# The bias of a relational graph layer: from a VectorE addition to a one-row TensorE matmul

## The chip, the cores and the metric

The kernel runs on one core of one Trainium2 chip. The metric is the device time of one execution in microseconds (us), measured for whole executions; three runs of the kernel before are at hand. One further view is the profile of one of these executions: every instruction of every engine with its start and its duration. The engines are TensorE (PE, with its weight loads listed apart as PEld), VectorE (DVE), ScalarE (ACT), GpSimd (POOL) and SyncE (SP), which issues most of the DMAs.

## What is computed

A graph of 3125 nodes with 256 features and 100,000 edges goes through one graph convolution and then four relational layers. Each relational layer multiplies the features by four relation matrices, gathers and sums the results over the edges, adds a product with a root matrix and a bias, normalises, scales, applies ELU and adds the residual. The change concerns the term `X @ root + bias`.

```python
def _rgcn_layer(X, W, root, bias, gamma, beta, src, dst, etype, inv_deg):
    h = jnp.einsum('ni,rio->rno', X, W)
    msg = h[etype, src] * inv_deg[:, None]
    agg = jax.ops.segment_sum(msg, dst, num_segments=X.shape[0])
    out = agg + X @ root + bias
    mu = jnp.mean(out, axis=-1, keepdims=True)
    var = jnp.mean(jnp.square(out - mu), axis=-1, keepdims=True)
    out = (out - mu) * jax.lax.rsqrt(var + EPS) * gamma + beta
    out = jax.nn.elu(out)
    return out + X
...
edge_index = jnp.stack([src, dst])
x = _layernorm(x + _L0_gnn_ref(x, L0_gnn_W, edge_index), axis=-1)
x = _layernorm(x + _L1_gnn_ref(x, L1_gnn_weights, L1_gnn_roots, L1_gnn_biases,
                               L1_gnn_ln_gamma, L1_gnn_ln_beta, edge_index, edge_type_4), axis=-1)
```

Everything is fp32; an fp32 matmul shows in the trace as two records.

## The kernel before, in words

The first 1250 us sort the edges by destination and build tables; they are untouched. Then come five passes, q = 0 to 4 (one for the convolution, four for the relational layers). The nodes are cut into NW = 25 windows of 128. The edges are cut into NT = 556 sparse tiles of 128 edges, ordered by window, so that a window has about 22 of them (`done_at[j]` is the tile with which window j is complete); the edges whose source lies in one of K = 8 often used chunks are treated as dense blocks instead.

Within a pass, for every sparse tile: GpSimd gathers 128 rows of a feature table (L590), VectorE (in pass 0 ScalarE) builds a 128 x 128 edge matrix (L1387), TensorE multiplies (L764) and VectorE adds the product to the window's sum in `acc` (L1408). Beside the tiles TensorE runs 32 dense matmuls per window (L741), and VectorE adds their sum (L1558). Edge matrices are made 12 tiles ahead. There are eight PSUM slots for the tile products, so TensorE can't be more than about six tiles ahead of VectorE's additions.

When a window is complete, VectorE and ScalarE normalise it while the tiles of the next window go on. The order is written out by hand, in tiles after `done_at[j]`:

- VectorE (`window_work`): statistics at 0 and 1, `inverse` (L1479) at 4 after ScalarE's square root (`window_sd`, L874), then centre, scale and `negative` at 5 to 7, `elu` at 10 after ScalarE's exponential (`window_exp`, L885), residual (L1505) at 11, and `root_added` (L1418) of the same window at 31 (27 in pass 0). As windows are about 22 tiles apart, place 31 of one window is place 9 of the next.
- TensorE (`window_work`): the transposes of the new features (L688) at 15, four products with the relation matrices (L696) from 19 on, and the two root products (`window_root`, L706) at 26 and 27, which in terms of the next window are its places 4 and 5. For the last window but one they all come after the last tile (place NT).
- ScalarE (`serve_messages`): one fixed sequence for each window: square root, exponential, the copy of the features, the copy of the transposes (L893), and the two halves of the relation products out of PSUM (`window_half_out`, L899), from where SyncE stores them (L509). For the last window the sequence is square root, the two halves of the window before, exponential, and so on. In pass 0 (`serve_first`) the same steps are put between the edge matrices.

The square root and the exponential need a table load each (ACT_TABLE_LOAD); the copies need none.

The root product shares its PSUM bank with the first half of the relation products, so `window_root` waits until that half is copied out. `root_added` adds the bias, which a DMA has spread over all 128 partitions, and writes the sum as the first content of the window's `acc` for the next pass. The semaphore `s_ev` tells that this is done; the next transposes, and TensorE, VectorE and SyncE at the start of the next pass, wait for it. At the end of a pass the gathers of the next one wait until the last window's features are stored.

Of the kernel before, what the change touches and what calls it, by code (L numbers as in the profile page):

```python
# [19 lines left out]
def build_program(nc, x, src, dst, etype, w0, weights, roots, biases, gammas, betas, out,  # L20
# [67 lines left out]
    with ctx:  # L88
# [45 lines left out]
        root_sb = sb("root_sb", [P, KT, D])  # L134
        bias_sb = sb("bias_sb", [P, D])
        gamma_sb = sb("gamma_sb", [P, D])
# [267 lines left out]
        def _(sp):  # L404
# [20 lines left out]
            def load_root(l):  # L425
                sp.dma_start(root_sb[:, :, :],
                             roots[bass.ds(l, 1), :, :].rearrange("l (k p) o -> p (l k) o", p=P)
                             ).then_inc(s_root, 16)
                sp.dma_start(bias_sb[:, :], biases[bass.ds(l, 1), :].to_broadcast([P, D])
                             ).then_inc(s_root, 16)  # L430

# [51 lines left out]
            for q in range(L + 1):  # L483
                if q > 0:
                    sp.wait_ge(s_hs, (q * NW + ONE0) * 16)
                    load_cache(q)

                    sp.wait_ge(s_hm, q * NW)
                    sp.wait_ge(s_ev, q * NW + ONE0)
                    if q < L:  # L490
                        load_weights(q)
                        load_root(q)
                    if q > 1:
                        load_affine(q - 1)
# [107 lines left out]
        def _(pe):  # L602
# [99 lines left out]
            def window_root(q, n, k):  # L702
                if k == 0:
                    pe.wait_ge(s_half_out, 2 * n + 1)
                    pe.wait_ge(s_root, (q + 1) * 32)
                mm = pe.matmul(root_ps[:, 0:D], xt[:, 0, k * P:(k + 1) * P], root_sb[:, k, :],  # L706
                               start=(k == 0), stop=(k == KT - 1))
                if k == KT - 1:
                    mm.then_inc(s_hm, 1)

# [135 lines left out]
        def _(act):  # L846
# [48 lines left out]
            def window_half_out(n, h):  # L895
                act.wait_ge(s_half, 2 * n + h + 1)
                if h == 0:
                    act.wait_ge(s_hs, (n + 1) * 16)
                act.copy(hout[:, 0, 2 * h * D:2 * (h + 1) * D], win_ps[h][:, :]  # L899
                         ).then_inc(s_half_out, 1)  # L900

            def final_sd(j):
                act.wait_ge(s_fin, j * NFIN + 4)
# [25 lines left out]

            def window_out(n):  # L930
                for h in range(2):
                    window_half_out(n, h)

            def serve_messages(q, last=False):
                for j in range(NW):
                    n = q * NW + j
                    v = window_at(mybir.EngineType.Activation, j)
                    window_sd(n)
                    if j == NW - 1 and not last:
                        window_out(n - 1)  # L940
                    window_exp(n - NW)
                    if last:
                        final_sd(j)
                    else:
                        window_features(n, v)
                        window_transposed(n)
                        if j != NW - 2:
                            window_out(n)

            def serve_first():  # L950
# [8 lines left out]
                for j in range(NW):  # L959
# [4 lines left out]
                    for h in range(2):  # L964
                        put(work, NT + BODY + 4 if j == NW - 2 else at0 + 18 + 2 * h,
                            lambda j=j, h=h: window_half_out(j, h))
                for t0 in range(0, NT, HALF):
                    tiles = range(t0, min(NT, t0 + HALF))
# [71 lines left out]
        def _(dve):  # L1040
# [373 lines left out]

            def root_added(n, v):
                dve.wait_ge(s_root, (n // NW + 1) * 32)
                dve.wait_ge(s_hm, n + 1)
                dve.tensor_tensor(cols(acc, v * D, D), root_ps[:, 0:D], bias_sb[:, :], ALU.add  # L1418
                                  ).then_inc(s_ev, 1)

            def first_work(n, v):
# [20 lines left out]
                def inverse():  # L1442
# [6 lines left out]

                return {0: scaled, 1: partial, 2: variance, 6: inverse,  # L1450
                        27: lambda: root_added(n, v)}

            def window_work(q, j, v):
# [56 lines left out]
                if q < L:  # L1510
                    work[31] = lambda: root_added(n, v)
                    return work
# [113 lines left out]
```

## Time and profile before

| what | value |
|---|---|
| median of 3 runs | 4919.57 us (4915.96 to 4919.82) |
| the profiled execution's own time | 4919.82 us |
| its span, first to last instruction | 4918.1 us |
| TensorE matmuls busy | 4442.8 us, 90% of the span |
| VectorE busy | 3605.9 us, 73% |
| ScalarE busy | 1385.4 us, 28% |
| GpSimd busy | 3118.8 us, 63% |
| the five passes | about 1255 to 4918 us |

The span is the time from the first to the last instruction in the profile; 1.7 us lie around it. Busy shares are averages over stages with different limits, so they say little by themselves; what bounds a stage is read from the idle time of its engines. TensorE's records are pipelined and overlap: the step from the start of one matmul to the start of the next tells its price, not the length of its record.

### The profile page before, as it was taken

What the parts mean: (1) busy time and instruction counts of PE and PEld (TensorE: products, weight loads), DVE (VectorE), ACT (ScalarE), POOL (GpSimd) and SP (SyncE); (2) the same over time, 40 slices, a digit from 0 to 9 for tenths busy, and PEclk for the clock granted to TensorE, in tenths of its full rate; (3) what the DMA queues carried; (4) which work ended last, traced back from release to release, by engine and by line L of the source; (5) the groups of instructions that cost most, each with busy time, mean ns of one, the idle gap of its engine ahead of it and who ended that gap; (6) DMA issues with size and microseconds to landing.
All of it is one profiled execution on the core that took longest, in us unless ns stands there. A gap on an engine that the chain in (4) does not pass through costs nothing.

```text
span 4918.1 us, 78674 instructions
## 1 busy us (share of the span) xinstructions
PE 4442.8 (90%) x20383; PEld 3357.1 (68%) x20383; DVE 3605.9 (73%) x9782; ACT 1385.4 (28%) x3465; POOL 3118.8 (63%) x3096
## 2 busy tenths in 40 slices
PE   6688888477899999899999899999899999899997
PEld 5444444234688887688887688887688887677775
DVE  7998888689677777577676567676567676677775
ACT  1016666441565655111111112111111111111111
POOL 0028888200577776677776677776677775777775
PEclk9899999689999999899999999999999999999998
DMA  2000000652566666766666666666666666666665
GB/s 60 1 1 1 1 1 1 247 221 76 161 202 199 204 200 182 235 198 197 200 201 175 216 199 199 197 197 175 216 198 199 198 199 169 206 179 184 176 182 146
DMA packets 412021, 787.05 MB, mean 160 GB/s; under 512 B 76907, under 2 KB 168377, under 8 KB 411568
## 3 DMA queue, kind: packets, MB, share of 16 engines
q0 software_dynamic: 143040, 365.21, 28.9%
q1 hardware_dynamic: 267504, 415.79, 25.2%
q8 instruction: 158, 2.59, 0.2%
q10 hardware_dynamic: 1152, 2.10, 0.1%
q14 instruction: 167, 1.37, 0.1%
HBM read 666.59 MB, written 115.89 MB: 159 GB/s over the span
## 4 chain that ended last, share of the span: by engine, by line
PE 72%; DVE 12%; issue 6%; DMA 5%; DVEq 1%; ACT 1%; POOL 1%; SPq 1%; ACTq 0%
PE psum L741 34%; PE psum L764 23%; PE psum L696 7%; DMA msg<-h_table,g_rel 2%; PE psum L799 2%; DVE arena L1219 2%; DVE arena L1281 2%; DVE arena L1268 2%; PE psum L706 2%; DVE found L1354 1%; DMA count_blocks<-emat 1%; PE psum L628 1%; PE psum L834 1%; DVE emat L1368 1%; POOL msg L590 1%
## 5 line engine op out<-in xcount | busy, mean ns | idle before, releaser
L590 POOL DMA_INDIRECT msg<-h_table,g_rel x1776 | 1698.9, 957 | 638.8 <-issue 330.8
L1408 DVE TENSOR_TENSOR arena<-arena,psum 128x256 f32 x2780 | 1155.8, 416 | 788.8 <-PE psum L764 760.6
L764 PE MATMUL psum<-msg,emat 128*128 128x256 f32 x4448 | 1317.0, 388 | 94.7 <-DMA msg<-h_table,g_rel 52.3
L764 PEld LDWEIGHTS psum<-msg,emat 128*128 128x128 f32 x4448 | 847.0, 193 | 369.1 <-issue 213.0
L1387 DVE TENSOR_SCALAR emat<-iota,node,weight 128x128 f32<-128x128 f32 x2224 | 803.0, 363 | 82.7 <-issue 13.4
L741 PE MATMUL psum<-arena,emat 128*128 128x256 f32 x3200 | 832.6, 384 | 26.7 <-issue 26.7
L590 POOL DMA_INDIRECT msg<-h_table,g_src x448 | 434.2, 969 | 478.6 <-PE psum L764 379.3
L572 POOL DMA_INDIRECT placed_rows<-leaving,idx x300 | 441.1, 1470 | 422.3 <-issue 388.7
L741 PEld LDWEIGHTS psum<-arena,emat 128*128 128x128 f32 x3200 | 616.1, 193 | 118.3 <-issue 32.2
L590 POOL DMA_INDIRECT hout<-h_table,g_rel x448 | 428.5, 957 | 174.1 <-issue 86.5
L799 PE MATMUL psum<-arena,emat 125*128 125x453 f16 x2000 | 447.6, 358 | 83.7 <-DVE arena L1281 83.7
L1354 DVE SCALAR_TENSOR_TENSOR found<-iota,key,arena 128x512 f16<-128x512 f32 x556 | 415.9, 748 | 81.6 <-issue 32.3
L696 PE MATMUL psum<-w_sb,xt 128*128 128x512 f32 x800 | 418.3, 611 | 1.8 <-ACT xt L893 1.8
L741 PE MATMUL psum<-arena,more_blocks 128*128 128x256 f32 x1600 | 410.0, 379 | 0.0
L764 PE MATMUL psum<-hout,emat 128*128 128x256 f32 x1112 | 332.4, 389 | 18.9 <-DMA hout<-h_table,g_rel 13.1
L799 PEld LDWEIGHTS psum<-arena,emat 125*128 125x128 f16 x2000 | 163.3, 98 | 258.7 <-DVE arena L1281 143.2
L1009 ACT ACTIVATE emat<-emat,arena 125x128 f16<-125x128 f16 x1000 | 302.9, 387 | 121.2 <-DVE emat L1260 121.2
L741 PEld LDWEIGHTS psum<-arena,more_blocks 128*128 128x128 f32 x1600 | 304.0, 190 | 41.3
L764 PEld LDWEIGHTS psum<-hout,emat 128*128 128x128 f32 x1112 | 212.8, 194 | 89.8 <-issue 55.8
L899 ACT COPY hout<-psum 128x512 f32<-128x512 f32 x200 | 116.2, 582 | 526.1 <-PE psum L696 525.9
L1558 DVE SCALAR_TENSOR_TENSOR arena<-psum,inv,arena 128x256 f32 x400 | 193.5, 484 | 96.6 <-DVE arena L1558 33.8
L741 PE MATMUL psum<-h_more,more_blocks 128*128 128x256 f32 x1000 | 256.0, 379 | 0.0
(248 smaller groups left out, 5379.5 us busy)
## 6 DMA issues: line engine op xcount, KB each, us to landing
emat<-count_blocks SPq DMA_DIRECT2D x496, 256.0 KB, 3.4
more_blocks<-count_blocks SPq DMA_DIRECT2D x496, 256.0 KB, 3.4
count_blocks<-emat SPq DMA_DIRECT2D x200, 256.0 KB, 2.3
h_table<-hout SPq DMA_DIRECT2D x100, 512.0 KB
msg<-h_table,g_rel POOLq DMA_INDIRECT x1776, 3.6
arena<-h_table SPq DMA_DIRECT2D x24, 512.0 KB, 7.6
msg<-h_table,g_src POOLq DMA_INDIRECT x448, 3.6
hout<-h_table,g_rel POOLq DMA_INDIRECT x448
```

Source lines behind the costliest of these rows:

```text
L572: pool.indirect_dma_start(out=placed_dram[:, :], out_offset=bass.IndirectOffsetOnAxis(ap=idx[0:EP, n:n + 1], axis=0), in_=leaving[:, n, :] ...
L590: pool.indirect_dma_start(out=slots[n % RING], out_offset=None, in_=table[:, :], in_offset=bass.IndirectOffsetOnAxis(ap=rows[:, t:t + 1], ...
L696: mm = pe.matmul(win_ps[h][:, :], xt[:, 0, k * P:(k + 1) * P], w_sb[:, k, 2 * h:2 * h + 2, :].rearrange("p r o -> p (r o)"), start=(k == 0 ...
L741: mm = pe.matmul(to, blocks[c][:, r * P:(r + 1) * P], rows, start=(c == 0 and first), stop=(c == K - 1 and last))
L764: pe.matmul(agg_ps[n % NPS], emat[:, n % BODY, :], slots[n % RING], start=True, stop=True).then_inc(s_mm, 1)
L799: pe.matmul(ps[half][:, 0:HB], slot[:, n, :], tile_hot[:, n, half * HB:(half + 1) * HB], start=False, stop=False)
L899: act.copy(hout[:, 0, 2 * h * D:2 * (h + 1) * D], win_ps[h][:, :]).then_inc(s_half_out, 1)
L1009: a = act.activation(slot[:, n, :], lane_hot[:, b, m, :], ACT.Copy, scale=val[:, bass.ds(i * SU + k, 1)])
L1354: return dve.scalar_tensor_tensor(found[:, :, :], key_v, key[:, t:t + 1], inv_v[:, :, bass.ds(w, 1), :].rearrange("p r w d -> p r (w d)"), ...
L1387: dve.tensor_scalar(emat[:, n % BODY, :], iota[:, 0:P], node[:, t:t + 1], weight[:, t:t + 1], ALU.is_equal, ALU.mult).then_inc(s_em, 1)
L1408: dve.tensor_tensor(a, a, agg_ps[n % NPS], ALU.add).then_inc(s_acc, 1)
L1558: s = dve.scalar_tensor_tensor(a, dense_ps[r // 2][:, r % 2 * D:(r % 2 + 1) * D], cols(inv, v + r * NW, 1), a, ALU.mult, ALU.add)
```

## The change

The bias is no longer spread over the partitions by its DMA: `bias_sb` has one row. TensorE adds it by a third matmul into the same PSUM sum, with one row of ones as weights. VectorE's `root_added` is gone; ScalarE copies the finished sum from PSUM to `acc` in the new `window_root_out`, behind the two halves of the same window. SyncE's wait for `s_ev` at the start of a pass is gone too.

```diff
-        bias_sb = sb("bias_sb", [P, D])
+        bias_sb = sb("bias_sb", [1, D])
...
-                sp.dma_start(bias_sb[:, :], biases[bass.ds(l, 1), :].to_broadcast([P, D])
-                             ).then_inc(s_root, 16)
+                sp.dma_start(bias_sb[:, :], biases[bass.ds(l, 1), :]).then_inc(s_root, 16)
...
                     sp.wait_ge(s_hm, q * NW)
-                    sp.wait_ge(s_ev, q * NW + ONE0)
...
                 if k == 0:
                     pe.wait_ge(s_half_out, 2 * n + 1)
                     pe.wait_ge(s_root, (q + 1) * 32)
-                mm = pe.matmul(root_ps[:, 0:D], xt[:, 0, k * P:(k + 1) * P], root_sb[:, k, :],
-                               start=(k == 0), stop=(k == KT - 1))
+                pe.matmul(root_ps[:, 0:D], xt[:, 0, k * P:(k + 1) * P], root_sb[:, k, :],
+                          start=(k == 0), stop=False)
                 if k == KT - 1:
-                    mm.then_inc(s_hm, 1)
+                    pe.matmul(root_ps[:, 0:D], ones[0:1, :], bias_sb[:, :],
+                              start=False, stop=True).then_inc(s_hm, 1)
...
+            def window_root_out(n, v):
+                act.wait_ge(s_hm, n + 1)
+                act.copy(cols(acc, v * D, D), root_ps[:, 0:D]).then_inc(s_ev, 1)
...
-            def window_out(n):
+            def window_out(n, v):
                 for h in range(2):
                     window_half_out(n, h)
+                window_root_out(n, v)
 
             def serve_messages(q, last=False):
+                u = None
                 for j in range(NW):
                     n = q * NW + j
                     v = window_at(mybir.EngineType.Activation, j)
                     window_sd(n)
                     if j == NW - 1 and not last:
-                        window_out(n - 1)
+                        window_out(n - 1, u)
                     window_exp(n - NW)
                     if last:
                         final_sd(j)
                     else:
+                        u = v
                         window_features(n, v)
                         window_transposed(n)
                         if j != NW - 2:
-                            window_out(n)
+                            window_out(n, v)
...
+                    put(work, NT + BODY + 4 if j == NW - 2 else at0 + 25,
+                        lambda j=j: window_root_out(j, number[j]))
...
-            def root_added(n, v):
-                dve.wait_ge(s_root, (n // NW + 1) * 32)
-                dve.wait_ge(s_hm, n + 1)
-                dve.tensor_tensor(cols(acc, v * D, D), root_ps[:, 0:D], bias_sb[:, :], ALU.add
-                                  ).then_inc(s_ev, 1)
...
-                return {0: scaled, 1: partial, 2: variance, 6: inverse,
-                        27: lambda: root_added(n, v)}
+                return {0: scaled, 1: partial, 2: variance, 6: inverse}
...
-                    work[31] = lambda: root_added(n, v)
```

## Rows read from the trace of the kernel before

**Rows 1.** The page, the chain of work that ended last: shares by engine.
```profile
PE 72%; DVE 12%; issue 6%; DMA 5%; DVEq 1%; ACT 1%; POOL 1%; SPq 1%; ACTq 0%
```
**Rows 2.** Stretches inside passes 0 and 3: length, PE, PEld, DVE, ACT, POOL busy, clock, DMA.
```profile
1283.00:1950.00 667.00, 663.00 (x2902) 545.00 (x2901) 504.53 (x1406) 402.38 (x1179) 504.16 (x520) 1.00 0.68 200
3500.00:4140.00 640.00, 640.00 (x2807) 528.34 (x2806) 451.76 (x1319) 120.03 (x184) 485.44 (x508) 1.00 0.67 198
```
**Rows 3.** Groups by line, TensorE, 3500 to 4140 us: busy, mean ns, idle before.
```profile
L706 PE MATMUL psum<-root_sb,xt 128*128 128x256 f32 x88 | 26.2, 379 | 0.0
```
**Rows 4.** Timeline, TensorE around a root product: start, duration, records.
```profile
3128.13 0.59 PE L706 MATMUL psum<-root_sb,xt 128*128 128x256 f32 x2
3128.57 1.03 PE L741 MATMUL psum<-arena,emat 128*128 128x256 f32 x4
3129.43 0.59 PE L764 MATMUL psum<-msg,emat 128*128 128x256 f32 x2
```
**Rows 5.** Groups by line of the whole span, VectorE and ScalarE.
```profile
L1408 DVE TENSOR_TENSOR arena<-arena,psum 128x256 f32 x2780 | 1155.8, 416 | 788.8 <-PE psum L764 760.6 <-DVE arena L1408 20.4 <-DVE arena L1558 1.3
...
L1418 DVE TENSOR_TENSOR arena<-psum,bias_sb 128x256 f32 x100 | 41.7, 417 | 41.2 <-PE psum L706 41.1
...
L893 ACT COPY xt<-psum 128x256 f32<-128x256 f32 x100 | 36.9, 369 | 211.0 <-PE psum L688 210.9
```
**Rows 6.** Timeline, first matmuls with few rows or columns, and the clock there.
```profile
163.68 1.13 PE L775 MATMUL psum<-emat,order_col 25*1 25x278 f32 x2
...
164.15 0.66 PE L775 MATMUL psum<-emat,order_col 25*1 25x278 f32 x1
...
165.28 0.79 PE L777 MATMUL psum<-emat,ones 100*1 100x350 f32 x1
...
166.39 0.54 PE L677 MATMUL psum<-arena,hout 125*125 125x400 f16 x1
...
166.72 0.54 PE L679 MATMUL psum<-arena,hout 125*125 125x400 f16 x1
...
164.70:164.80 0.10, 0.10 (x2) 0.50 0.00 0
```
**Rows 7.** Timeline, a 25-row matmul and the 128-row ones behind it.
```profile
42.82 0.40 PE L634 MATMUL psum<-hout,ones 25*128 25x25 f32 x2 [2.58 <-DVEq L1101]
...
43.15 0.33 PE L611 MATMUL psum<-ident,X 128*128 128x128 f32 x1
...
43.15 0.55 PE L611 MATMUL psum<-ident,X 128*128 128x128 f32 x3
```
**Rows 8.** Timeline, ScalarE, VectorE and TensorE within one window of pass 2.
```profile
3122.89 1.28 ACT L874 ACT_TABLE_LOAD   x1
3125.62 0.29 ACT L874 ACTIVATE wsd<-wmv,eps_col 128x1 f32<-128x1 f32 x1 [1.44 <-DVE wmv L1475]
...
3128.79 0.15 DVE L1479 RECIPROCAL wrstd<-wsd 128x1 f32<-128x1 f32 x1
...
3137.92 0.42 DVE L1505 SCALAR_TENSOR_TENSOR hout<-hout,X 128x256 f32<-128x256 f32 x1
...
3141.52 0.38 PE L688 MATMUL psum<-ident,hout 128*128 128x128 f32 x2
```
**Rows 9.** Timeline, the end of pass 2.
```profile
3439.02 0.58 ACT L899 COPY hout<-psum 128x512 f32<-128x512 f32 x1 [1.13 <-PE psum L696]
3439.62 1.28 ACT L885 ACT_TABLE_LOAD   x1
...
3439.96 0.42 DVE L1418 TENSOR_TENSOR arena<-psum,bias_sb 128x256 f32 x1 [2.02 <-PE psum L706]
...
3442.42 0.44 PE L688 MATMUL psum<-ident,hout 128*128 128x128 f32 x2 [2.57 <-DVE hout L1505]
```
**Rows 10.** Timeline, the end of pass 0.
```profile
1972.29 0.42 DVE L1418 TENSOR_TENSOR arena<-psum,bias_sb 128x256 f32 x1 [3.04 <-PE psum L706]
...
1973.01 0.60 ACT L880 ACTIVATE hout<-hout,wnmr,wrstd 128x256 f32<-128x256 f32 x1 [2.47 <-DVE wnmr L1447]
```

## The prediction

> **What bounds the kernel now.** I read the chain of waits first. It gives TensorE 72% of the span [rows 1], but that includes the sort, so I then cut the span into stretches. Inside pass 3 TensorE is busy for all 640.00 of 640.00 us at the full granted clock, VectorE for 451.76 and ScalarE for 120.03 us; inside pass 0 it is 663.00 of 667.00 us [rows 2]. Passes 1 and 2 look like pass 3, by the same view. Thus TensorE has no gap in which something new could hide. The groups by line agree: the 88 records of the root product in that stretch had no idle time before them [rows 3]. VectorE's 2780 additions waited 760.6 us for TensorE [rows 5]: VectorE follows, with 188 us to spare in 640 [rows 2], 8.2 us in each of its 23 windows. So relief for VectorE buys nothing inside a pass, and each added step of TensorE costs its whole length. Only at the ends of the passes does TensorE wait for the normalisation of the last windows; there the order on ScalarE and VectorE counts.
>
> **The price of one matmul.** From start to start, two fp32 matmuls of 256 columns (four records) take 3129.43 - 3128.57 = 0.86 us, so one costs 0.43, and so does the root product (3128.13 to 3128.57) [rows 4]. The new matmul streams 256 columns too, with one row instead of 128. Does the price follow the rows? The nearest rows are matmuls of 25 rows and 278 columns: their step is 164.15 - 163.68 = 0.47 us per record at a granted clock of 0.50 [rows 6]. A full-row record of 256 columns takes half of 0.43, 0.215, at the full clock, so 0.43 at half of it, and by columns 0.47 for 278. Hence fewer rows are no discount. Lower bound of one bias matmul: 0.43 us.
>
> **The price of changing the number of rows.** The trace has few matmuls with at most 32 rows, but each stands beside one with many, and there steps are lost. From the last 25-row matmul (164.15) to the second of 100 rows (165.28) are 1.13 us; one step of 0.46 and one of 0.46 x 350/278 = 0.58 (by columns) make 1.04, so 0.09 are lost, with weights of one column. From there (165.28) to the next but one of 125 rows and 125 weight columns (166.39) are 1.11 us, where 0.58 and 0.33 (166.72 - 166.39) make 0.91: 0.20 lost. The clock there was at the lower of its two levels, 0.50 [rows 6]. At 43 us, a pair of 25-row matmuls with 25 columns takes 43.15 - 42.82 = 0.33 us until the 128-row ones begin, while 128-row records with five times the columns follow each other in (0.55 - 0.33)/2 = 0.11 [rows 7], the rate of the full clock. Next to two such steps, 0.22, that is at least 0.11 lost; with the 25 columns counted as a fifth of 128 (2 x 0.02) it is 0.29, of which one load that lay open after the idle time is to be taken off (0.11, the difference of 0.20 and 0.09): 0.18. I read this as the array emptying before weights for another number of rows go in, and the load then lying open. In the layers load and matmul overlap without a gap. The bias matmul has such a change on either side: 128 rows to 1, and 1 to 128, each with 128 columns of weights. I take 0.20 each, by the row with about as many weight columns; bounds 0 (the loss belongs to those places alone) and 0.22 (0.20 and the rounding of four times). So one bias costs 0.43 + 2 x 0.20 = 0.83 us.
>
> The Trainium skill, TensorEngine Tiling, section Key Properties, says that changing the tiling mode, as distinct from the tile, drains TensorE; one row falls into a mode of 32 rows there. By that rule the two lost steps are to be expected here, and the trace agrees with its 0.09 and 0.20 us.
>
> **The sum, inside the passes.** There are 100 windows with a root product (25 in each of passes 0 to 3). In each pass the last two lie after the last tile, so 92 are inside: 92 x 0.83 = 76.4 us.
>
> **The sum, at the ends of the passes.** For the last window but one ScalarE now copies the root sum before it may load the table of the exponential, and the exponential, VectorE's elu and residual, and the last window's transposes hang behind it. In pass 2 the load started at 3439.62, right behind the second half; VectorE's `root_added` started at 3439.96, which is when the root product was done [rows 9]. Now: 3439.96 + 0.20 (change of rows) + 0.43 (bias) + 0.37 (ScalarE's copy of 128 x 256 out of PSUM [rows 5]) = 3440.96, so the load starts 1.34 us later, and so do the transposes at 3442.42. The 0.42 us of `root_added` were hidden behind the load, so their removal gives nothing back. Passes 1 and 3 have the same pattern: 3 x 1.34 = 4.0 us. At the end of pass 0 no table is loaded, and `root_added` was itself on the path, ahead of `inverse`: ScalarE normalised at 1973.01. Now its copy waits until 1972.29 + 0.20 + 0.85 (the bias at the lower clock) = 1973.34 and takes 0.37: 0.70 later [rows 10]. The last window's bias runs while the store of its features is under way; nothing waits for it before the gathers have landed. Together 4.7 us.
>
> **What costs nothing, and by what cover.** VectorE loses 100 additions of 417 ns, 41.7 us [rows 5]; TensorE is the bound, so 0. ScalarE's new copy inside a pass has a side effect: it stands ahead of the next window's square root and its table load. In the window at 3128 the root product begins its last matmul at 3128.13; its result is out at about 3128.7, the bias' at 3129.35. Copy 0.37, load 1.28, square root 0.29 [rows 5, 8]: 3131.3. VectorE's `inverse` ran at 3128.79 [rows 8], so VectorE, which works in order, now stands still for about 2.5 us; queued behind it are the edge matrices, the additions and the steps up to the residual. What covers it: edge matrices are 12 tiles ahead, the additions may lag by about six tiles of 1.3 us, 7 us; and the 8.2 us to spare in each window let VectorE catch up. The residual (3137.92 before) has 3.2 us until TensorE's transposes at 3141.52 [rows 8]. Without that cover it would cost 92 x 2.5 = 230 us; I take 0. In pass 0 VectorE has 162 us to spare in 667 [rows 2] and sheds one addition per window; 0. The DMA of the bias is one row instead of 128 copies, issued a pass ahead of its use: 0. SyncE's wait for `s_ev` stands right behind one for `s_hm`; then come the loads of weights, first used 11 tiles or more later: 0. Behind the wait stand in SyncE's queue also the refills of the dense blocks; earlier by one copy at most: 0.
>
> **Sum.** 76.4 + 4.7 = 81 us on the profiled execution's own 4919.82 us (0.25 above the median of the runs): 5001 us, 1.6% slower.
>
> **The rivals.** (a) No loss at the changes of rows: the weights are fetched ahead as in the rest of the stream. Then 92 x 0.43 = 39.6, at the ends 3 x 1.14 + 0.5 = 3.9: 43.5, 4963 us. For it: in thousands of steps of the layers no load lies open. Against it: the three places of [rows 6, 7]. The Trainium skill, TensorE: Matmul & The Clock Gate, section Step-by-step: what each phase is for, lets a weight load pass ahead of running matmuls when it goes to the background buffer; by that rule alone this case would hold, and no run here has yet shown a one-row matmul. (b) ScalarE's later square root holds up TensorE: if VectorE's standstill exceeds about 7 us, or its lag still shows at the transposes (3.2 us of slack), each further us costs 92 us. From 0.3 us on it is 30 us more: 5030 us. Against it: the cover above. (c) VectorE's relief decides, on the other side: if the stretches were paced by VectorE, 92 x 0.42 = 38.6 us would come back and the bias matmul would hide in TensorE's gaps: 4881 us. It decides only where TensorE idles for more than 0.83 us per window; in pass 3 it idles 0.00, in pass 0 0.16 [rows 2]. (d) The bias matmul is nearly free, as one row of 128 would have it: within 0.2% of before. Against it: the 25-row steps [rows 6]. That the change doesn't do what it says can't be: the addition is gone from VectorE's list either way.
>
> **How the numbers follow.** Forecast 0.63, (a) 0.25, (b) 0.07, (c) 0.03, (d) 0.02. The likeliest case reaches from 92 x 0.73 + 4.3 = 71 (0.15 per change) to 92 x 0.87 + 5 = 85 us (0.22): 4991 to 5005 us by itself. The range for 8 in 10 takes in (a) with some slack below and stops short of (b): 4958 to 5012 us. A difference of 0.2%, 10 us, is about what a measurement of this kernel can tell from none. Faster by more: 0.03 (c); within: 0.02 (d); slower by more: 0.95.
>
> **What would show it.** Inside a pass the step from one window to the next grows by 0.83 us (0.43 under (a)) with TensorE still busy throughout; on the timeline the bias' two records start 0.4 us, not 0.2, behind the last root record, and so does the matmul behind them. The additions' wait for TensorE grows by some 100 us. `inverse` waits for the square root by about 2.5 us per window. At the ends of passes 1 to 3 the exponential's load starts some 1.3 us later. The prediction is wrong if TensorE shows waits for edge matrices or free PSUM slots inside a pass (b), or if the bias costs its columns alone (a).

## The result, and the profile after

The changed kernel takes 4995.2 us (median of 4 runs, 4990.6 to 4996.8) against 4918.7 us before (4 runs, 4916.0 to 4919.8): the ratio is 1.0155, with a 95% interval of 1.0143 to 1.0167. That is 76.5 us slower; the forecast was 81 us (5001 us, range 4958 to 5012). The profiled execution has a span of 4994.8 us, 76.7 more than before.

The page's chain of work that ended last, shares by engine, answers to [rows 1]: TensorE still leads.

```profile
PE 71%; DVE 12%; issue 6%; DMA 4%; POOL 3%; DVEq 1%; ACT 1%; SPq 1%; ACTq 0%
```

Stretches inside passes 0 and 3 (length, busy time of PE, PEld, DVE, ACT and POOL, granted clock, DMA share, GB/s) answer to [rows 2]:

```profile
1290.00:1960.00 670.00, 666.68 (x2879) 537.28 (x2878) 491.18 (x1359) 405.22 (x1187) 501.16 (x515) 1.00 0.66 196
3560.00:4190.00 630.00, 630.00 (x2731) 510.25 (x2730) 426.61 (x1243) 120.65 (x195) 471.41 (x494) 1.00 0.67 195
```

TensorE is busy for the whole stretch, as before, and the clock is the same. But in each us it does less: 2731 records in 630 us are 4.33 per us, 2807 in 640 were 4.39. So the busy share can't show the change; the distance between windows does. The groups by line of TensorE for 3560 to 4190 us show the new matmul beside the root product, with no idle time before either ([rows 3]):

```profile
L704 PE MATMUL psum<-root_sb,xt 128*128 128x256 f32 x86 | 25.6, 379 | 0.0
L707 PE MATMUL psum<-bias_sb,ones 1*128 1x256 f32 x42 | 14.6, 426 | 0.0
```

The timeline of TensorE around one bias matmul answers to [rows 4] (start, duration over all records, engine, line, tiles, number of records):

```profile
3121.14 0.59 PE L704 MATMUL psum<-root_sb,xt 128*128 128x256 f32 x2
3121.66 0.69 PE L707 MATMUL psum<-bias_sb,ones 1*128 1x256 f32 x2
3122.29 1.13 PE L740 MATMUL psum<-arena,emat 128*128 128x256 f32 x4
3123.25 0.59 PE L763 MATMUL psum<-msg,emat 128*128 128x256 f32 x2
```

From the root matmul to the bias are 0.52 us where 0.43 is the price of a matmul; from the bias to the next 0.63; and the two dense matmuls behind it take 0.96 instead of 0.86. Together 2.11 us, where four matmuls at 0.43 would be 1.72: 0.39 us are lost. The timeline of the weight loads shows where:

```profile
3120.92 0.41 PEld L704 LDWEIGHTS psum<-root_sb,xt 128*128 128x128 f32 x2
3121.66 0.29 PEld L707 LDWEIGHTS psum<-bias_sb,ones 1*128 1x128 f32 x2 [0.33 <-issue]
3122.28 0.30 PEld L740 LDWEIGHTS psum<-arena,emat 128*128 128x128 f32 x2 [0.33 <-issue]
```

In the stream of 128-row matmuls each load runs beside the record ahead of it: the first root load starts at 3120.92, its matmul at 3121.14, 0.22 later. The second root record starts at 3121.14 + 0.215 = 3121.35, half the price of a matmul later, and beside it the bias' weights would have been loaded. They are loaded at 3121.66 instead, 0.31 later. Of this 0.22 is the price of the record, and 0.09 pass before the load begins. Then the load lies open: the second one follows 0.11 behind (0.29 us for two loads of 0.18 each), and I take that as what a load costs here. 0.09 + 0.11 = 0.20 us, and much the same again at 3122.28, on the way back to 128 rows. The matmul records of the bias and of the first dense product start together with their loads, so single steps on the timeline mislead there, and only the sum tells the price.

The distance between windows is read from the first root record of windows 0 and 22 of pass 2, before and after:

```profile
2791.18 0.59 PE L706 MATMUL psum<-root_sb,xt 128*128 128x256 f32 x2
...
3405.55 0.59 PE L706 MATMUL psum<-root_sb,xt 128*128 128x256 f32 x2
```
```profile
2832.05 0.59 PE L704 MATMUL psum<-root_sb,xt 128*128 128x256 f32 x2
...
3464.49 0.59 PE L704 MATMUL psum<-root_sb,xt 128*128 128x256 f32 x2
```

Divided by 22: 27.926 us before, 28.747 after, 0.821 us more. Passes 1 and 3 give the same to the last digit; pass 0 goes from 28.18 to 28.94.

ScalarE and VectorE in the same window (timeline, [rows 8]; in brackets the idle time before and what ended it):

```profile
3122.48 0.37 ACT L903 COPY arena<-psum 128x256 f32 x1 [6.60 <-PE psum L707]
3122.87 1.28 ACT L873 ACT_TABLE_LOAD   x1
3124.16 0.29 ACT L873 ACTIVATE wsd<-wmv,eps_col 128x1 f32<-128x1 f32 x1
...
3124.49 0.16 DVE L1480 RECIPROCAL wrstd<-wsd 128x1 f32<-128x1 f32 x1 [3.63 <-ACT wsd L873]
```

The square root waits for the bias' copy and its table load, and VectorE stands still for 3.63 us. The table of waits sums this up, first line after, and how much VectorE's additions wait for TensorE, second line (760.6 us before, [rows 5]):

```profile
DVE wrstd L1480 <- ACT wsd L873: 172.7, 64, 3.6
...
DVE arena L1416 <- PE psum L763: 679.7, 696, 13.8
```

The new wait is paid out of VectorE's spare time: the additions' wait for TensorE falls by 80.9 us. At the end of pass 2 the order is as forecast from [rows 9]: bias, copy, table load, exponential, transposes (timeline):

```profile
3493.34 2.08 PE L704 MATMUL psum<-root_sb,xt 128*128 128x256 f32 x4 [3.92 <-ACT hout L898]
...
3495.35 1.22 PE L707 MATMUL psum<-bias_sb,ones 1*128 1x256 f32 x2
3496.69 0.37 ACT L903 COPY arena<-psum 128x256 f32 x1 [2.91 <-PE psum L707]
3497.08 1.28 ACT L884 ACT_TABLE_LOAD   x1
...
3499.87 0.69 PE L686 MATMUL psum<-ident,hout 128*128 128x128 f32 x2 [3.31 <-DVE hout L1506]
```

The times are not as forecast. Before, the table load started 0.02 us behind the copy of the second half ([rows 9]). Now that copy ends at 3493.78 and the load starts at 3497.08, 3.30 us later:

```profile
3492.73 1.05 ACT L898 COPY hout<-psum 128x512 f32<-128x512 f32 x2
```

The four root records take 2.08 us and the bias' two 1.22. Before, the root records took 1.03:

```profile
3438.82 1.03 PE L706 MATMUL psum<-root_sb,xt 128*128 128x256 f32 x4
```

Stretches of TensorE, one before and two after (length, busy time, granted clock, DMA share, GB/s), show that the clock was at the lower of its two levels, behind 3.9 us in which TensorE had nothing to do:

```profile
3439.00:3440.00 1.00, 0.85 (x4) 1.00 0.00 0
```
```profile
3489.40:3493.30 3.90, 0.02 (x1) 0.95 0.00 0
3493.34:3496.60 3.26, 3.22 (x6) 0.50 0.45 161
```

More that was not forecast lies ahead of it. The chain of waits before the change, at the end of pass 2, led through a gather that took 14.10 us to land:

```profile
3418.59 14.10 DMA msg<-h_table,g_rel
3432.83 1.19 PE psum L764 x2
3434.02 4.98 PE psum L696 x8
```

and SyncE's own timeline shows what went on beside it, four and then four refills of dense blocks for the next pass:

```profile
3404.01 8.96 SPq L518 DMA_DIRECT2D emat<-count_blocks  x4
3415.24 8.32 SPq L518 DMA_DIRECT2D more_blocks<-count_blocks  x4
```

After the change the last gather starts at 3465.06, 20.8 us ahead of the products of the last window but one (15.2 us before the change), and TensorE takes the last tiles without waiting for a gather (timelines of GpSimd and TensorE):

```profile
3465.06 0.95 POOL L588 DMA_INDIRECT msg<-h_table,g_rel  x1 [0.30 <-issue]
...
3482.80 3.19 PE L763 MATMUL psum<-msg,emat 128*128 128x256 f32 x14
3485.82 3.60 PE L694 MATMUL psum<-w_sb,xt 128*128 128x512 f32 x8
```

**Where the 76.7 us are.** The 88 distances between windows 0 and 22 of the four passes give 16.9 + 3 x 18.1 = 71.1 us, and the four bias matmuls of window 22, at the same 0.82 each, 3.3: 74.4 us inside the passes. The first root product of pass 0 comes 4.4 us later, and it lies before any bias matmul. Over the twelve profiled executions told of here that moment lies between 1284.2 and 1289.9 us after the first matmul, without any order by kernel, so this is scatter of the sort ahead. What is left for the ends of the passes (and pass 4) is -2.1 us. The medians give a similar figure: 76.5 - 74.4 leaves 2.1 us for all that lies outside the window steps, if the sort is taken as equal. The kernels of experiments 5 and 7 below have the same window step and order, and the same account leaves -3.3 and +1.8 for them. So the ends together came to about nothing, give or take 3 us.

### The profile page after: what moved, and what is told of

Read it like the earlier page. It is cut to its first block, busy times and chain, and to the rows that moved or that the text cites. A ratio compares the mean times of both kernels' runs of the same rounds, so it can differ in the third digit from the quotient of the medians.

```text
span 4994.8 us, 79070 instructions
## 1 busy us (share of the span) xinstructions
PE 4517.6 (90%) x20583; PEld 3371.0 (67%) x20583; DVE 3576.0 (72%) x9682; ACT 1408.2 (28%) x3565; POOL 3114.7 (62%) x3096
## 4 chain that ended last, share of the span: by engine, by line
PE 71%; DVE 12%; issue 6%; DMA 4%; POOL 3%; DVEq 1%; ACT 1%; SPq 1%; ACTq 0%
PE psum L740 32%; PE psum L763 22%; PE psum L694 7%; POOL msg L588 2%; PE psum L798 2%; DVE arena L1227 2%; DVE arena L1289 2%; DMA msg<-h_table,g_rel 2%; DVE arena L1276 2%; PE psum L704 2%; PE psum L833 1%; PE psum L707 1%; DMA count_blocks<-emat 1%; DVE found L1362 1%; PE psum L626 1%
## 5 line engine op out<-in xcount | busy, mean ns | idle before, releaser
L763 PE MATMUL psum<-hout,emat 128*128 128x256 f32 x1112 | 333.2, 388 | 21.3 <-DMA hout<-h_table,g_rel 13.6
L988 ACT ACTIVATE emat<-hout,ones 128x128 f32<-128x128 f32 x556 | 205.8, 397 | 215.4 <-PE psum L763 211.8
```

The costliest lines, as they stand in the source:

```text
L763: pe.matmul(agg_ps[n % NPS], emat[:, n % BODY, :], slots[n % RING], start=True, stop=True).then_inc(s_mm, 1)
L988: act.activation(emat[:, t % BODY, :], square[:, i * P:(i + 1) * P], ACT.Relu, bias=ones[:, 0:1], scale=-1.0).then_inc(s_em, 1)
```

## The experiments

The median of the kernel before was 4912.4 us beside experiments 1 to 4, 4916.9 beside 5 to 8 and 4912.4 beside 9 and 10, against 4918.7 above, so times are compared with the one beside them. The edits are made in the changed kernel, that of experiment 9 in the kernel before. The window step is always the one worked out above, in pass 2 (passes 1 and 3 agree with it within 0.001 us).

**1. The bias matmul with 128 rows.**

```diff
-        bias_sb = sb("bias_sb", [1, D])
+        bias_sb = sb("bias_sb", [P, D])
...
-                sp.dma_start(bias_sb[:, :], biases[bass.ds(l, 1), :]).then_inc(s_root, 16)
+                sp.dma_start(bias_sb[:, :], biases[bass.ds(l, 1), :].to_broadcast([P, D])
+                             ).then_inc(s_root, 16)
...
-                    pe.matmul(root_ps[:, 0:D], ones[0:1, :], bias_sb[:, :],
+                    pe.matmul(root_ps[:, 0:D], ident[:, :], bias_sb[:, :],
                               start=False, stop=True).then_inc(s_hm, 1)
```

> The bias matmul uses all 128 rows: identity weights and a bias spread over 128 partitions, so the same sum. Theory (the one-row matmul costs its columns, 0.43 us, plus 2 x 0.195 us for the changes of the number of rows): the step between windows inside passes 1 to 3 falls from 28.75 us to 27.93 + 0.43 = 28.36 us, and the time from 4995 to about 4958 us. Rival (the loss has to do with any matmul put there, its semaphore, or the sum it continues): the step stays at 28.75 and the time at 4995 us.

Measured: 4957.1 us, ratio 1.0095 (1.0079 to 1.0110), 44.7 us above before; window step (3433.26 - 2809.41)/22 = 28.357 us. The timeline of TensorE shows the bias now 0.43 us behind the root matmul, and the next 0.43 behind the bias:

```profile
3121.98 0.59 PE L705 MATMUL psum<-root_sb,xt 128*128 128x256 f32 x2
3122.41 0.59 PE L708 MATMUL psum<-bias_sb,ident 128*128 128x256 f32 x2
3122.84 1.03 PE L741 MATMUL psum<-arena,emat 128*128 128x256 f32 x4
```

So a matmul with all rows costs 0.431 us of the 0.821, and 0.390 us belong to the one row. The time fell a little less than expected: 4958 us was meant against 4918.7, 39 us, where 44.7 were measured.

**2. No bias matmul; ScalarE's copy stays.** The result lacks the bias.

```diff
-                pe.matmul(root_ps[:, 0:D], xt[:, 0, k * P:(k + 1) * P], root_sb[:, k, :],
-                          start=(k == 0), stop=False)
+                mm = pe.matmul(root_ps[:, 0:D], xt[:, 0, k * P:(k + 1) * P], root_sb[:, k, :],
+                               start=(k == 0), stop=(k == KT - 1))
                 if k == KT - 1:
-                    pe.matmul(root_ps[:, 0:D], ones[0:1, :], bias_sb[:, :],
-                              start=False, stop=True).then_inc(s_hm, 1)
+                    mm.then_inc(s_hm, 1)
```

> No bias matmul at all; the bias is left out of the result. ScalarE's copy stays. Theory (TensorE's added matmul is the whole cost inside the passes, ScalarE's place in the order costs nothing there): the window step is 27.93 us as before the change, VectorE still waits 1 to 3 us per window for the square root, and the time is 4917 to 4924 us; the waits for gathers at the ends of passes 1 to 3 are back (8 us in pass 2 before, none with the change). Rival (ScalarE's copy holds up the window): above 4930 us, with a longer window step.

Measured: 4913.3 us, ratio 1.0003 (0.9994 to 1.0012); window step (3407.23 - 2792.87)/22 = 27.926 us, that of the kernel before. So TensorE's added matmul is the whole cost inside the passes. The waits still show ScalarE's late square root, without any price:

```profile
DVE wrstd L1479 <- ACT wsd L872: 138.4, 72, 3.0
```

The expectation for the ends of the passes held in part: in the last 20 us before the products of the last window but one, the steps between TensorE's records were longer than usual by 3.4, 0.5 and 1.4 us in passes 1 to 3, against 4.8, 7.7 and 4.8 before, so some of the waits for gathers came back, but not the 8 us of pass 2.

**3. Two one-row matmuls in a row.** The bias is added twice.

```diff
-                    pe.matmul(root_ps[:, 0:D], ones[0:1, :], bias_sb[:, :],
-                              start=False, stop=True).then_inc(s_hm, 1)
+                    for last in (False, True):
+                        mm = pe.matmul(root_ps[:, 0:D], ones[0:1, :], bias_sb[:, :],
+                                       start=False, stop=last)
+                    mm.then_inc(s_hm, 1)
```

> Two one-row bias matmuls in a row; the bias is added twice. Theory (the loss belongs to the change of the number of rows, which two in a row share): one more price of the columns only, window step 28.75 + 0.43 = 29.18 us, time about 5036 us. Rival (each one-row matmul loses its 0.39 us by itself): step 29.57 us, about 5071 us.

Measured: 5039.4 us, ratio 1.0260 (1.0244 to 1.0276); window step (3495.55 - 2853.61)/22 = 29.179 us, 0.432 more than with one. The loss belongs to the change of rows, which both share, not to the matmul. The time itself grew by 127.0 us, and the window steps with window 22 account for 114.0 of it (in experiment 1 for 38.4 of 44.7). Against experiment 2, which ran beside them, the traces put 9.1 us more (experiment 1: 4.5) behind window 22 of each pass, at the ends and in pass 4; what is left beyond that stays open.

**4. The bias on TensorE, the copy on VectorE.**

```diff
             def window_root_out(n, v):
-                act.wait_ge(s_hm, n + 1)
-                act.copy(cols(acc, v * D, D), root_ps[:, 0:D]).then_inc(s_ev, 1)
+                return
...
+            def root_added(n, v):
+                dve.wait_ge(s_hm, n + 1)
+                dve.tensor_copy(cols(acc, v * D, D), root_ps[:, 0:D]).then_inc(s_ev, 1)
...
-                return {0: scaled, 1: partial, 2: variance, 6: inverse}
+                return {0: scaled, 1: partial, 2: variance, 6: inverse,
+                        27: lambda: root_added(n, v)}
...
+                    work[31] = lambda: root_added(n, v)
```

> The bias stays on TensorE, but VectorE copies the finished sum at its old place and ScalarE does nothing new. Theory: the square root is on time again, VectorE's 173 us of waiting for it vanish, the window step stays at 28.75 us; at the ends of passes 1 to 3 the exponential's table load no longer waits for the bias, worth 1 to 2 us each: 4989 to 4995 us. Rival (ScalarE's late square root is part of the cost): 10 us or more below 4995.

Measured: 4989.3 us, ratio 1.0159 (1.0145 to 1.0173); window step (3464.33 - 2831.89)/22 = 28.747 us, as with ScalarE's copy. VectorE's wait for the square root is no longer in the table of the longest waits. By ratio there is no difference from the changed kernel (1.0155); ScalarE's half of the change costs nothing that can be measured in the time. At the ends it shows in the trace: from the products of the last window but one to the last window's transposes are 12.1, 11.8 and 11.8 us in passes 1 to 3, against 12.7, 14.0 and 13.4 with ScalarE's copy, 1.5 us less on average. Before the change they were 9.3, 8.6 and 9.2, so most of that growth has another source than which engine copies.

**5 to 7. Other numbers of rows.** `bias_sb` gets 32, 64 or 96 rows, of which the first is the bias and the rest are zero.

```diff
-        bias_sb = sb("bias_sb", [1, D])
+        bias_sb = sb("bias_sb", [64, D])
...
-                sp.dma_start(bias_sb[:, :], biases[bass.ds(l, 1), :]).then_inc(s_root, 16)
+                sp.dma_start(bias_sb[0:1, :], biases[bass.ds(l, 1), :]).then_inc(s_root, 16)
...
+            pool.memset(bias_sb[:, :], 0.0)
...
-                    pe.matmul(root_ps[:, 0:D], ones[0:1, :], bias_sb[:, :],
+                    pe.matmul(root_ps[:, 0:D], ones[0:64, :], bias_sb[:, :],
```

> The bias matmul has 64 rows (64 rows of ones as weights; of bias_sb the first row is the bias and 63 are zero, so the same sum). Theory (two changes between sizes of the array of 32, 64 and 128 rows are lost): 64 is another size than 128, window step inside passes 1 to 3 28.75 us, as with one row. Rival (the loss comes with very few rows alone): 28.36 us, as with all 128.

> The bias matmul has 96 rows (first row the bias, 95 zero rows, the same sum). Theory (sizes of 32, 64 and 128): 96 rows fall into the size of 128, nothing is lost, window step 28.36 us. Rival (any other number of rows than the neighbours' costs a change): 28.75 us.

> The bias matmul has 32 rows (first row the bias, 31 zero rows, the same sum). Theory: as with one row, 28.75 us per window. Rival (the fewer rows, the more is lost): between 28.36 and 28.75 us.

| rows of the bias matmul | window step in pass 2 (us) | over 27.926 |
|---|---|---|
| 1 (the change) | 28.747 | 0.821 |
| 32 | (3463.86 - 2831.42)/22 = 28.747 | 0.821 |
| 64 | (3460.30 - 2827.82)/22 = 28.749 | 0.823 |
| 96 | (3434.04 - 2810.09)/22 = 28.361 | 0.435 |
| 128 | 28.357 | 0.431 |

One execution each (4997.5, 4992.1 and 4957.8 us for 32, 64 and 96 rows). TensorE's timeline with 64 and with 96 rows:

```profile
3144.71 0.59 PE L705 MATMUL psum<-root_sb,xt 128*128 128x256 f32 x2
3145.23 0.70 PE L708 MATMUL psum<-bias_sb,ones 64*128 64x256 f32 x2
3145.86 1.13 PE L741 MATMUL psum<-arena,emat 128*128 128x256 f32 x4
```
```profile
3122.71 0.59 PE L705 MATMUL psum<-root_sb,xt 128*128 128x256 f32 x2
3123.14 0.60 PE L708 MATMUL psum<-bias_sb,ones 96*128 96x256 f32 x2
3123.58 1.03 PE L741 MATMUL psum<-arena,emat 128*128 128x256 f32 x4
```

The loss is all or nothing: 1, 32 and 64 rows pay it in full, 96 and 128 don't. With 96 rows the bias' weights are loaded beside the root product's second record again (timeline of the loads):

```profile
3122.93 0.41 PEld L708 LDWEIGHTS psum<-bias_sb,ones 96*128 96x128 f32 x2
```

The loss doesn't grow as rows get fewer, and a number other than the neighbours' is not enough for it. The Trainium skill, TensorEngine Tiling, section Tiling Modes, lists arrays of 128, 64 and 32 rows and says that a change between modes drains TensorE; by that rule 96 rows share the mode of 128, and the five steps above agree with it.

**8. The bias in one bf16 record.** 128 rows, identity weights; the upper 16 bits of the fp32 bias are read as bf16, the lower ones are left out.

```diff
-                    pe.matmul(root_ps[:, 0:D], ones[0:1, :], bias_sb[:, :],
+                    pe.matmul(root_ps[:, 0:D],
+                              ident[:, :].bitcast(mybir.dt.bfloat16)
+                              .rearrange("p (d t) -> p d t", t=2)[:, :, 1],
+                              bias_sb[:, :].bitcast(mybir.dt.bfloat16)
+                              .rearrange("p (d t) -> p d t", t=2)[:, :, 1],
                               start=False, stop=True).then_inc(s_hm, 1)
```

> The bias matmul has 128 rows and reads the upper 16 bits of weights and bias as bf16 (identity weights are exact, the low part of the bias is left out), so it is one record instead of two. Theory (columns and records set the price, no change of rows): 256 columns in one bf16 pass take about 0.11 us, window step 27.93 + 0.11 = 28.04 us; TensorE is then just slower than GpSimd's gathers (556 x 1.251 us), so the pass ends gain as with the 128-row fp32 bias; time 0.1 to 0.3% above before. Rival (changing the data type costs a stop like the change of rows): step 28.2 to 28.5 us.

Measured: 4923.4 us, ratio 1.0015 (1.0006 to 1.0024); window step (3414.22 - 2797.37)/22 = 28.039 us, 0.113 over before. The step follows the columns and the number of records, one instead of two; changing the data type between neighbours shows no stop:

```profile
3135.68 0.59 PE L705 MATMUL psum<-root_sb,xt 128*128 128x256 f32 x2
3136.11 0.28 PE L708 MATMUL psum<-bias_sb,ident 128*128 128x256 bf16 x1
3136.23 1.02 PE L741 MATMUL psum<-arena,emat 128*128 128x256 f32 x4
```

92 x 0.113 = 10.4 us; the medians differ by 6.5. The time is where it was expected, the gain at the ends isn't (see below). Of all versions with the bias on TensorE this one comes closest, and it still isn't faster than VectorE's addition, which was hidden.

**9 and 10. The refills at the end of a pass, later.** In the kernel before and in the changed one, the eight refills for the first window of the next pass go behind the loads of its table rows.

```diff
                 if q > 0:
                     sp.wait_ge(s_hs, (q * NW + ONE0) * 16)
                     load_cache(q)
+                    refill(NW - 1, 0, q - 1)
...
                 if q < L:
-                    refill(NW - 1, 0)
                     store(NW - 2)
                     store(NW - 1)
```

> The kernel before the change, with one thing moved: the eight refills of the dense blocks for the first window of the next pass (2 MB, issued by SyncE while the last gathers of a pass are under way) go behind the loads of the next pass's table rows. Theory (at the ends of passes 1 to 3 TensorE waited for the last gathers because their landing took 10 to 14 us beside these refills): the last gather lands in about 4 us, the stretch from the root product of the third last window to the products of the last but one falls from 25.4 to 28.3 us to about 20.5 to 22 us, and 2 to 5 us per pass end are gained there; the next pass may give them back if its first dense blocks come later. Rival (GpSimd's rate alone makes the gathers late): that stretch stays at 25 us or more.

> The changed kernel with the same move of the refills. Theory: here the last gather is issued 20 us ahead and lands before it is used, so the stretch stays at 21.3 us and nothing is gained at the ends; the time is that of the changed kernel or above it by what the later refills cost in the next pass. Rival: a gain as large as in the kernel before.

From the root product of window 22 to the products of window 23 (the last but one), and from there to the last window's transposes, in us, for passes 1, 2 and 3:

| kernel | to the products | from there to the transposes |
|---|---|---|
| before | 25.4, 28.3, 25.4 | 9.3, 8.6, 9.2 |
| before, refills late (9) | 20.5, 21.5, 22.3 | 10.7, 9.8, 8.6 |
| no bias (2) | 24.0, 21.0, 22.0 | 9.1, 11.4, 10.1 |
| changed | 21.3, 21.3, 21.3 | 12.7, 14.0, 13.4 |
| changed, refills late (10) | 21.3, 21.3, 21.3 | 13.7, 14.1, 13.2 |

Measured: (9) 4917.8 us, ratio 1.0012 (1.0003 to 1.0022); (10) 5000.1 us, ratio 1.0179 (1.0164 to 1.0195). Both theories held in the stretch, the first not in full: without the refills beside them, the last gathers of the kernel before hold up TensorE by 0 to 2 us instead of 5 to 8 (the median landing of the gathers into `msg` issued in 3405 to 3420 us was 6.2 us, in the same stretch of the kernel before 9.9), and the changed kernel has nothing to gain. The expected landing in about 4 us was not reached. As a whole neither kernel is faster: the stretch from the last window's products in pass 0 to the first root product of pass 1 grew from 84.0 to 90.8 us, and from 82.1 to 90.2 in the changed kernel. In (9) that gives back 6.8 of the 14.8 us gained on the way to the products. That the time is still 5.4 us above the kernel beside it is not covered by these stretches, whose trace of before comes from another job.

## Why the prediction was right, and the step that missed

**TensorE bounds the passes** ([rows 1 to 3]): right. In experiments 1, 2, 3 and 8 the window step is 0.431, 0, 1.253 and 0.113 us over that of the kernel before, each within 0.01 us of what was expected from TensorE's work alone, while VectorE and ScalarE had the same new order throughout.

**The price of the matmul** ([rows 4, 6]): 0.43 us by its columns, however few its rows; 0.431 measured with 128 rows, and 0.432 for a second one of one row.

**The change of rows** ([rows 6, 7]): forecast 2 x 0.20, measured 0.821 - 0.431 = 0.390 us, 2 x 0.195. The mechanism is right: the load waits and then lies open, as the timeline of the loads shows, which puts the loss on the load that isn't made beside the matmul ahead. That the size is right to 0.005 us is in part luck. The 0.20 was read between a matmul of 100 rows and one of 125, at half the clock. By experiment 6 a step from 96 rows to 128 loses nothing, so the rows are hardly what cost 0.20 there; the number of weight columns went from 1 to 125 and the type from fp32 to f16 as well, and no run here separates them. So this place was not of the kind that the sum needed. The place that matches the bias (25 rows, then 128, both with 128 weight columns, at the full clock) had given 0.18, but only after a load taken off by way of that same 0.20. The rule that the prediction cites from the Trainium skill, TensorEngine Tiling, section Key Properties, is that a change of the tiling mode drains TensorE. The bias agrees with it, by the 0.09 us before its load begins; the 0.20 us between 100 and 125 rows, which the prediction counted for the rule, isn't such a change by its rows. Rival (a), which leaves the loss out, is what experiment 1 measures: 44.7 us, against its 43.5.

**Inside the passes**: forecast 92 x 0.83 = 76.4 us, measured 74.4. The missing 2 us are 92 x 0.01 and pass 0, where the step grew by 0.766 instead of 0.821, 22 x 0.055 = 1.2 us. TensorE had 4.0 idle us in 667 there before ([rows 2]) and 3.3 in 670 after, which covers about half of the 1.2; the rest isn't traced.

**ScalarE's copy inside a pass**: forecast was a standstill of VectorE of some 2.5 us per window at no cost. Measured 172.7 us in 64 waits, 2.7 each; no cost by experiments 2 (ratio 1.0003) and 4 (same step). Rival (b) is out. So is (c): without 41.7 us of additions VectorE only waited elsewhere, and the changed kernel is slower; and (d), since the one row costs 0.82 us. Two of the prediction's own signs missed. The additions' wait for TensorE was to grow by some 100 us and fell by 81: TensorE's longer windows and the dropped additions give VectorE more time to wait, but the standstill, which the prediction had at 92 x 2.5 us, takes more than that out of it. And the bias' records start 0.3 us behind the last root record, not 0.4, as they are listed with their load.

**The ends of the passes: the step that missed.** Forecast +4.7 us, found about nothing (-2.1 in the profiled pair, 2.1 by the medians). Only pass 0 went as forecast: from the products to the transposes 13.9 us became 14.7, 0.8 against the 0.7 of [rows 10]. In passes 1 to 3 two things were wrong, in opposite directions, so it is luck that the total was off by so little.

First, the wait for gathers ahead of the products is gone. GpSimd's step from gather to gather is 1.251 us (the median), TensorE's mean step per tile before was 27.926/22.24 = 1.256 (556 tiles in 25 windows are 22.24): the two were level. GpSimd, which may be 20 tiles ahead, stayed some 11 to 17 us ahead through the pass, and its last gather went out 14 to 15 us before the products, beside 2 MB of refills. In pass 2 its landing took 14 us. With 28.747/22.24 = 1.293 us per tile the lead grows, to 24 us by the middle of the pass and 20.8 at the end, and 4.8, 7.7 and 4.8 us of TensorE's waiting are gone, though gathers issued from 3452 to 3466 us still took 7.2 us to land as a median. [Rows 9] began after the waits for gathers, so the prediction didn't look at them. The lead is 20.1 to 21.2 us in experiments 1 and 3 as well, 12.7 to 15.2 in passes 1 to 3 before and without the bias. That the refills stretch the landing is shown by experiment 9. In experiment 8, at 28.039/22.24 = 1.261 us per tile, the lead was still 13 to 15 us; in experiment 1, at 1.275, it was 20. So experiment 8's expectation of a gain at the ends missed.

Second, what follows the products takes longer than forecast. TensorE no longer stops before them, so VectorE, which used that stop to catch up, ends its last additions 5.4 to 5.8 us behind the start of the products instead of 1.4. In pass 2 these are its last ones before and after the change, from products at 3434.02 and 3485.82:

```profile
3434.82 0.42 DVE L1408 TENSOR_TENSOR arena<-arena,psum 128x256 f32 x1 [0.15 <-DVE arena L1408]
```
```profile
3491.15 0.42 DVE L1416 TENSOR_TENSOR arena<-arena,psum 128x256 f32 x1 [0.15 <-DVE arena L1416]
```

ScalarE's square root follows them, ScalarE's halves follow the square root, and TensorE idles until the first half is out. Its root and bias matmuls then run at a granted clock that is at the lower level for all or most of the stretch (0.76, 0.50 and 0.57 on average in passes 1 to 3, 1.00 in the kernel before). So the table load starts 2.3, 3.3 and 3.0 us behind the second half's copy, where the prediction's sum has 1.34, with every matmul at the full clock. Experiment 4 takes only 1.5 us of this back, as VectorE then makes the copy itself. In all, the stretch from the root product of window 22 to the products shrinks by 4.1, 7.0 and 4.1 us with the bias in it, and the stretch from there to the transposes grows by 3.4, 5.4 and 4.2.

## What to carry to other kernels

On an engine that is busy throughout, an added instruction costs its whole step, and work taken off an engine that follows it gives nothing back; the busy share stays the same, so look at the distance between two repeats of the same instruction. At the end of a stage a slower engine can meet waits that have vanished, so the sum there has to start before the last waits, and has to ask which clock TensorE will have behind an idle stretch. A bias by a matmul with one row of ones is cheap only in the number of rows: in a stream of 128-row fp32 matmuls it costs its columns and two stops of 0.195 us. If it must be on TensorE, use all 128 rows, and a bf16 copy if the precision allows.

## What the runs showed of the hardware

- A matmul of 1, 32 or 64 rows between matmuls of 128 rows (fp32, 128 weight columns, full clock) lost 0.39 us in all; one of 96 rows lost 0.004 us. Two of one row in a row lost it once. The weights of the one-row matmul were loaded at 3121.66, 0.31 us later than beside the record ahead; those of the 96-row one were loaded beside it.
- A bf16 matmul of 128 rows and 256 columns amid fp32 ones added 0.113 us, against 0.431 for fp32, with no loss for the change of type.
- A gather of 128 rows landed in 3.6 us as a median, but in 14.10 us at the end of pass 2, beside a burst of 256 KB refills on SyncE's queue. That a slower consumer can shorten the wait at the end of a stage, by letting the producer's lead grow from 15 to 21 us, was not expected.
- At the end of pass 2 four root records took 1.03 us at a granted clock of 1.00 before the change, and 2.08 us at 0.50 after it, behind 3.9 us without a matmul.
